# Queries' sums of squares in a fused decoder layer: transposes and VectorE sums in place of products with a column of ones

## The diff under test

The squares of a tile of queries are transposed by TensorE (112 partitions of queries, 128 free columns) into columns of the two turn banks that the slot's own transposes leave free: 376 to 503 beside the keys, 336 to 463 beside the probabilities. VectorE sums each pair of banks along the free axis into `q_ss`. This is done for one batch ahead of the keys' transposes and for the next one ahead of the probabilities', in slots 0, 1, 4 and 5 of each pair. The addition of epsilon moves from VectorE to GpSimd, and GpSimd's power is done for two batches at a time. The first four batches of the first pair are turned ahead of the slots, into the banks `y_ps` and `c_ps`. The bank `y_ps` no longer takes any sums, and the waits that this asked for are gone.

```diff
@@
         wv_hi, wv_lo = sb("wv_hi", [P, CC, PW], F32R), sb("wv_lo", [P, CC, PW], F32R)
         wo_hi, wo_lo = sb("wo_hi", [P, 2, D], F32R), sb("wo_lo", [P, 2, D], F32R)
         gain = env["gain"]
-        q_ms, q_scale = sb("q_ms", [P, 2, 2, HALF]), sb("q_scale", [P, 2, 2, HALF])
+        q_ss, q_ms, q_scale = (sb(n, [P, 2, 2, HALF]) for n in ("q_ss", "q_ms", "q_scale"))
         k_ss, k_ms, k_inv, sum_eps = (env[n] for n in "k_ss k_ms k_inv sum_eps".split())
         nat = sb("nat", [P, 2, 2, KT_N * CD], F32R)
         probs = sb("probs", [P, 2, 2, KV])
@@
         y_ps = ps("y_ps", [P, BANK])
 
         names = """wv_loaded wo_loaded pads_set wv_hi_done wv_lo_done wo_hi_done wo_lo_done
-            qss_ready qms_done q_scale_done
+            first_turned qss_done qms_done q_scale_done
             kT_ready kT_hi_done kT_lo_done scores_ready max_done bias_ready exp_done inv_done probs_done
             probsT_ready probsT_hi_done probsT_lo_done c_ready cT_hi_done cT_lo_done o_ready oT_hi_done oT_lo_done
             y_ready y_added nat_raw_1_loaded nat_hi_done nat_lo_done nat_0_stored nat_1_stored nat_0_loaded nat_1_loaded""".split()
@@
                 return None
             return 4 * (s // B) + p
 
-        def squares_after(s):
-
-            k = {0: 0, 4: 1}.get(s % B)
-            if s == 0 or k is None or 2 * (s // B) + k >= 2 * PAIRS:
+        def squares_in(s):
+
+            m = {0: 0, 1: 1, 4: 2, 5: 3}.get(s % B)
+            if s < HALF or m is None:
                 return None
-            return 2 * (s // B) + k
+            return HALF * (s // B) + m
+
+        def pair_of(x, m, n=2):
+
+            return x[0:T, m % HALF // 2, :, m % 2 * 2:m % 2 * 2 + n]
 
         def joined_in(s):
 
@@
             pool.memset(kT_hi[:, :, KV:KVP].bitcast(F32), 0.0).then_inc(sem["pads_set"], 1)
             pool.memset(kT_lo[:, :, KV:KVP].bitcast(F32), 0.0).then_inc(sem["pads_set"], 1)
 
-            def query_scale(i, k):
-
-                g = k % 2
-                hold(pool, sem["qms_done"], i, 2, k + 1)
-                hold(pool, sem["exp_done"], i, 2 * B, B * (k - 1))
-                pool.tensor_tensor(q_scale[0:T, g], q_ms[0:T, g], env["neg_half"][0:T, 0:2 * HALF].rearrange(
-                    "p (a b) -> p a b", a=2), ALU.pow).then_inc(sem["q_scale_done"], 1)
+            def query_scale(i, m, n=2):
+
+                pairs = n // 2
+                hold(pool, sem["qss_done"], i, B, 2 * (m + pairs))
+                pool.tensor_tensor(pair_of(q_ms, m, n), pair_of(q_ss, m, n), sum_eps[0:T, 0:1].unsqueeze(2).broadcast_to(
+                    [T, 2, n]), ALU.add).then_inc(sem["qms_done"], pairs)
+                hold(pool, sem["qms_done"], i, HALF, m + pairs)
+                hold(pool, sem["exp_done"], i, 2 * B, 2 * (2 * (m + pairs) - B))
+                pool.tensor_tensor(pair_of(q_scale, m, n), pair_of(q_ms, m, n), env["neg_half"][0:T, 0:2 * n].rearrange(
+                    "p (a b) -> p a b", a=2), ALU.pow).then_inc(sem["q_scale_done"], pairs)
 
             def set_consts():
 
@@
                     ln_power(pool, 0)
                 if s in (N - 2, N - 1):
                     first_low(pool, 1 if s == N - 2 else 3, "up_lo_g")
-                k = squares_after(s)
-                if k is not None:
-                    query_scale(i, k)
-
-            query_scale(0, 0)
+                m = squares_in(s)
+                if m is not None:
+                    query_scale(i, m)
+
+            query_scale(0, 0, HALF)
             run_slots(pool, slot, HEAD, 0, PAIRS)
 
             def up_low(u):
@@
                 hold(act, sem["q_ready"], i, 4, p + 1)
                 act.activation(qT_hi[:, h, g * HT:(g + 1) * HT], y_ps[:, 0:HT], ACT.Copy,
                                scale=gain[:, 0:1]).then_inc(sem["q_hi_done"], 1)
-                if h == 0:
-                    hold(act, sem["qss_ready"], i, 2, p // 2)
                 act.activation(q_sq[:, h, :], y_ps[:, 0:HT], ACT.Square).then_inc(sem["q_sq_done"], 1)
 
             def slot(s, i):
@@
                                          in1=qT_hi[:, h, cols].bitcast(F32), op0=ALU.mult,
                                          op1=ALU.subtract).then_inc(sem["q_lo_done"], 1)
 
-            def mean_squares(i, k):
-                hold(dve, sem["qss_ready"], i, 2, k + 1)
-                hold(dve, sem["q_scale_done"], i, 2, k - 1)
-                dve.tensor_scalar(q_ms[0:T, k % 2].rearrange("p a b -> p (a b)"), y_ps[0:T, 0:2 * HALF], XA_DH * RMS_EPS,
-                                  None, ALU.add).then_inc(sem["qms_done"], 1)
+            def square_sum(i, s, second):
+
+                m = squares_in(s)
+                if m is None:
+                    return
+                at = KT_N * T if second else KVP
+                hold(dve, sem["qms_done"], i, HALF, m + 1 - HALF)
+                dve.tensor_reduce(pair_of(q_ss, m)[:, :, second:second + 1].rearrange("p h b -> p (h b)"),
+                                  turn_ps[0:T, :, at:at + XA_DH], AX_X, ALU.add).then_inc(sem["qss_done"], 1)
+
+            def first_square_sums():
+
+                dve.wait_ge(sem["first_turned"], 1)
+                for h, bank in enumerate((y_ps, c_ps)):
+                    dve.tensor_reduce(q_ss[0:T, 0, h, :], bank[0:T, :].rearrange("p (b d) -> p b d", b=HALF), AX_X,
+                                      ALU.add).then_inc(sem["qss_done"], 2)
 
             def slot(s, i):
                 u = s - 3
@@
                     hold(dve, sem["kT_hi_done"], i, B, u + 1)
                     dve.tensor_tensor(kT_lo[:, :, 0:KV], turn_ps[:, :, 0:KV], kT_hi[:, :, 0:KV].bitcast(F32),
                                       ALU.subtract).then_inc(sem["kT_lo_done"], 1)
+                    square_sum(i, s, 0)
                 u = s - 5
                 if 0 <= u < N and tile_of(u) is not None:
                     t = tile_of(u)
@@
                     hold(dve, sem["bias_ready"], i, B, u)
                     dve.tensor_reduce(row_max[0:T, u % 2, :], scores_ps[0:T, :, 0:KV], AX_X, ALU.max).then_inc(sem["max_done"], 1)
                     hold(dve, sem["max_done"], i, B, u + 1)
-                    hold(dve, sem["q_scale_done"], i, 2, 2 * (u // B) + u % B // HALF + 1)
+                    hold(dve, sem["q_scale_done"], i, HALF, u // 2 + 1)
                     hold(dve, sem["exp_done"], i, 2 * B, 2 * (u - 1))
                     dve.scalar_tensor_tensor(out=bias[0:T, u % 2, :], in0=row_max[0:T, u % 2, :], scalar=-1.0,
                                              in1=q_scale[0:T, u % B // HALF, :, u % HALF], op0=ALU.mult,
@@
                     hold(dve, sem["probsT_hi_done"], i, B, u + 1)
                     dve.tensor_tensor(probsT_lo[0:KT], turn_ps[0:KT, :, 0:KT_N * T], probsT_hi[0:KT].bitcast(F32),
                                       ALU.subtract).then_inc(sem["probsT_lo_done"], 1)
+                    square_sum(i, s, 1)
                 u = s
                 if u < N:
                     hold(dve, sem["kinv_done"], i, B, u + 1)
@@
                 p = proj_after(s)
                 if p is not None:
                     queries_out(i, p)
-                k = squares_after(s)
-                if k is not None:
-                    mean_squares(i, k)
                 if s in (N - 2, N - 1):
                     first_low(dve, 0 if s == N - 2 else 2, "up_lo_v")
 
             dve.wait_ge(sem["gain_ready"], 1)
-            mean_squares(0, 0)
+            first_square_sums()
             run_slots(dve, slot, HEAD, 0, PAIRS)
 
             def up_low(u, *chunks):
@@
                                         c == 0, c == DC - 1)
                 mm.then_inc(sem["q_ready"], 1)
 
-            def sum_squares(i, k):
-
-                hold(pe, sem["q_sq_done"], i, 4, 2 * k + 2)
-                hold(pe, sem["q_lo_done"], i, 4, 2 * k + 2)
+            def turn_squares(i, s, second):
+
+                m = squares_in(s)
+                if m is None:
+                    return
+                at, b = KT_N * T if second else KVP, m % 2 * 2 + second
+                hold(pe, sem["q_sq_done"], i, 4, 4 * (m // HALF) + 2 * (m % HALF // 2) + 2)
                 for h in range(2):
+                    pe.transpose(turn_ps[0:T, h, at:at + XA_DH], q_sq[:, h, b * T:(b + 1) * T], ident[:])
+
+            def squares_taken(i, s, second):
+
+                m = squares_in(s)
+                if m is not None:
+                    hold(pe, sem["qss_done"], i, B, 2 * m + 1 + second)
+
+            def turn_first_squares():
+
+                pe.wait_ge(sem["q_sq_done"], 2)
+                pe.wait_ge(sem["q_lo_done"], 2)
+                for h, bank in enumerate((y_ps, c_ps)):
                     for b in range(HALF):
-                        at = h * HALF + b
-                        mm = pe.matmul(y_ps[0:T, at:at + 1], q_sq[:, h, b * T:(b + 1) * T], env["ones"][:, 0:1],
-                                       start=True, stop=True)
-                mm.then_inc(sem["qss_ready"], 1)
```

(25 more changed lines are left out.)

## The program it belongs to

```python
def rmsnorm(x, g, eps=EPS):
    var = jnp.mean(jnp.square(x), axis=-1, keepdims=True)
    return x * jax.lax.rsqrt(var + eps) * g
...
q = (hidden_states @ Wq).reshape(B, Sq, H, D)
k = (encoder_hidden_states @ Wk).reshape(B, Skv, H, D)
v = (encoder_hidden_states @ Wv).reshape(B, Skv, H, D)
q = rmsnorm(q, gq)
k = rmsnorm(k, gk)
scores = jnp.einsum('bqhd,bkhd->bhqk', q, k) * scale
attn = jax.nn.softmax(scores, axis=-1)
out = jnp.einsum('bhqk,bkhd->bqhd', attn, v)
out = out.reshape(B, Sq, H * D)
return out @ Wo
```

## Where the time went without the edit

| what | value |
|---|---|
| median of 3 runs | 1089.64 us (1089.12 to 1092.11) |
| the profiled execution's own time | 1097.23 us |
| its span in the trace | 1095.5 us |
| TensorE matmuls busy, whole span | 1045.8 us (95%) |
| VectorE busy, whole span | 687.0 us (63%) |
| ScalarE busy, whole span | 525.0 us (48%) |
| GpSimd busy, whole span | 512.7 us (47%) |
| from 165 to 780 us, most of the cross-attention | TensorE 606.86 us of 615, VectorE 413.70, ScalarE 312.43, GpSimd 283.69; granted clock 0.99 |
| products with ones (line 1822) in that stretch | 256 instructions, 27.9 us busy |

### Profiler output for the unedited kernel

The page is one execution under the profiler, slowest core; times in us unless marked ns, Lnnn a source line. Parts: engine busy times, 40 slices in busy tenths (PEclk is TensorE's granted clock), DMA queues, the critical chain, the costliest instruction groups (busy, mean ns, idle before and its releaser), DMA issues.

```text
span 1095.5 us, 20319 instructions
## 1 busy us (share of the span) xinstructions
PE 1045.8 (95%) x7134; PEld 931.0 (85%) x7134; DVE 687.0 (63%) x1406; ACT 525.0 (48%) x1033; POOL 512.7 (47%) x469
## 2 busy tenths in 40 slices
PE   6999888999999999999999999999998989999997
PEld 5866568899999999999999999999886877777786
DVE  4277765677666666666676666676675355455447
ACT  5355545555455454555545455545542245556510
POOL 0166756663533533533533533533473534555443
PEclk9999999999999999999999999999999989999999
DMA  8100104324333233233233233234210749999833
GB/s 282 63 30 1 58 16 144 143 103 144 110 113 109 90 113 105 92 114 109 92 110 112 86 112 108 93 111 142 90 74 1 295 144 387 382 380 389 337 112 110
DMA packets 44697, 153.46 MB, mean 140 GB/s; under 512 B 3704, under 2 KB 3704, under 8 KB 41568
## 3 DMA queue, kind: packets, MB, share of 16 engines
q1 hardware_dynamic: 42400, 145.38, 37.2%
q0 software_dynamic: 2240, 7.34, 2.0%
HBM read 130.04 MB, written 22.66 MB: 139 GB/s over the span
## 4 chain that ended last, share of the span: by engine, by line
PE 67%; POOL 6%; issue 5%; DVE 4%; ACT 2%; another core or an unknown queue 1%; POOLq 0%; DVEq 0%; ACTq 0%
PE ex_raw_ey_ps L2050 5%; PE xa_y_ps L86 5%; PE xa_y_ps L88 5%; PE xa_y_ps L87 5%; PE ex_raw_gu_ps L86 4%; PE ex_raw_gu_ps L88 4%; PE ex_raw_gu_ps L87 4%; PE xa_c_ps L1842 3%; PE xa_c_ps L1837 3%; PE xa_turn_ps L1873 3%; PE xa_c_ps L1838 3%; PE xa_turn_ps L1915 3%; PE front_k_ps L86 3%; PE xa_y_ps L1822 3%; PE front_k_ps L88 2%
## 5 line engine op out<-in xcount | busy, mean ns | idle before, releaser
L1478 DVE TENSOR_TENSOR xa_kT_lo<-xa_turn_ps,xa_kT_hi 128x750 fp32r<-128x750 f32 x63 | 59.2, 939 | 119.3 <-ACT xa_kT_hi L1301 119.3
L1196 POOL TENSOR_TENSOR k_ms<-k_ss,sum_eps 125x6 f32<-125x6 f32 x63 | 12.7, 201 | 249.3 <-DVE k_ss L1493 249.3
L1211 POOL TENSOR_TENSOR xa_probs<-xa_probs,xa_inv_sum 112x750 f32<-112x750 f32 x63 | 97.9, 1554 | 63.4 <-DVE xa_inv_sum L1527 63.4
L1837 PE MATMUL xa_c_ps<-xa_probsT_hi,xa_nat 125*128 125x224 f32 x384 | 92.7, 276 | 2.7 <-ACT xa_probsT_hi L1317 2.7
L1838 PE MATMUL xa_c_ps<-xa_probsT_hi,xa_nat 125*128 125x224 f32 x384 | 92.5, 274 | 0.0
L1199 POOL TENSOR_TENSOR k_inv<-k_ms,neg_half 125x6 f32<-125x6 f32 x63 | 83.5, 1326 | 8.3 <-POOL k_ms L1196 6.7
L1323 ACT ACTIVATE xa_probs<-xa_scores_ps,xa_bias,xa_q_scale 112x375 f32<-112x375 f32 x126 | 82.8, 662 | 8.5 <-DVE xa_bias L1503 5.6
L1297 ACT ACTIVATE front_k_sq<-front_k_ps 125x512 f32<-125x512 f32 x63 | 37.7, 598 | 95.9 <-PE front_k_ps L88 94.6
L1317 ACT CAST xa_probsT_hi<-xa_turn_ps 125x672 fp32r<-125x672 f32 x62 | 44.7, 721 | 80.1 <-PE xa_turn_ps L1915 80.1
L1837 PEld LDWEIGHTS xa_c_ps<-xa_probsT_hi,xa_nat 125*128 125x128 f32 x384 | 73.7, 192 | 3.6 <-issue 3.1
L86 PE MATMUL front_k_ps<-land_xa_wk_hi,land_xa_ctx 128*125 128x256 f32 x252 | 74.3, 295 | 1.0 <-DVE front_k_hat L1519 0.7
(11 more groups left out here) (364 smaller groups left out, 3481.5 us busy)
## 6 DMA issues: line engine op xcount, KB each, us to landing
xa_nat<-ctx_split SPq DMA_DIRECT2D x56, 750.0 KB
ex_raw_raw<-in_w_units SPq DMA_DIRECT2D x15, 1408.0 KB, 8.2
ex_raw_raw<-in_w_units SPq DMA_DIRECT2D x15, 768.0 KB
land_ex_raw<-in_w_units SPq DMA_DIRECT2D x8, 1408.0 KB, 8.7
land_ex_raw<-in_w_units SPq DMA_DIRECT2D x8, 768.0 KB, 8.0
ctx_split<-xa_nat SPq DMA_DIRECT2D x8, 750.0 KB
sorted_x<-ex_raw_y_sb SPq DMA_DIRECT2D x7, 768.0 KB, 10.5
ex_raw_x_nat<-sorted_x SPq DMA_DIRECT2D x21, 256.0 KB, 8.9
```

What stands on the lines that cost most here:

```text
L1211: pool.tensor_tensor(probs[0:T, u % 2], probs[0:T, u % 2], inv_sum[0:T, u % 2, :].unsqueeze(2).broadcast_to([T, 2, KV]), ALU.mult).then_in ...
L1478: dve.tensor_tensor(kT_lo[:, :, 0:KV], turn_ps[:, :, 0:KV], kT_hi[:, :, 0:KV].bitcast(F32), ALU.subtract).then_inc(sem["kT_lo_done"], 1)
L1837: pe.matmul(c_view[:, c], nat[0:KT, u % 2, 0, at], probsT_hi[0:KT, :, cols], start=(t == 0), stop=False)
```

## On the chip

The kernel after takes 1065.01 us (median of 4 executions, 1063.67 to 1065.30), the kernel before beside it 1090.28 us (1089.12 to 1092.11).

The account below looks back on a forecast made before the run. TensorE was taken to bound the stage from 165 to 780 us: 25.1 + 3.7 - 13.7, about 15 us off, less 3 to 4 us of stalls and under 1 us at the start, net about 12: 1077 us, range 1070 to 1087.

Parts of the forecast that it names:

- the direction: Whole kernel: faster at chance 0.84, within 0.3% at 0.08, slower at 0.08.
- The queue: TensorE, stage from 165 to 780 us: 25.1 us of products with ones go, 13.7 us of transposes come.
- The wait for the joined values: TensorE ahead of the product groups: waits for the joined values' low part go, 3.7 us.
- The price on VectorE: VectorE's sums, 25 us, delay the turned probabilities' low part: stalls of 3 to 4 us over 30 slots.
- The clock: TensorE in the stage from 165 to 780 us: the prediction has no term for its clock.
- The way to the other side: Reductions and two-step scale on GpSimd delay normalised keys 0.9 us a slot; 27 us back, about 1101 us; slower: 0.08.

## Afterwards

### Why the forecast had the direction and half of the size

**The queue: right.** The forecast took off 25.1 us for 256 one-column instructions (16 groups of eight products, two instructions each) and put on 13.7 us for 128 transposes. A transpose of squares cost 0.11 us in the trace after, 0.107 was taken.

**The wait for the joined values: too small.** The groups stood behind a wait of TensorE for the low part of the joined values, in whose bank they wrote. The forecast credited 3.7 us for it, the idle time of TensorE's matmuls. With the sums kept as products but moved to another bank, so that this wait alone was gone, a pair of heads took 80.50 us instead of 81.36, 6.5 us over the 7.5 pairs that the change acts on. The idle time of the weight loads, 6.1 us, was the better row: in slot 4 of a pair the weight load was idle 0.58 us where the matmul was idle 0.39, and in slot 0 it was idle 0.18 us where the matmul was not idle at all.

**The price on VectorE: size by luck, place wrong.** 3 to 4 us of stalls were expected ahead of the low part of the turned probabilities (0.1 to 0.2 us in each of 30 slots, which would be 3 to 6; the forecast's terms thus leave 10 to 12 us, where 12.6 were taken off). That wait came to 0.3 us, as in the kernel before. What was given back lies in part at the next slot's output, whose wait of 2.7 us in all, up to 0.5 at a time, is by the kernel's order for the low part of its weights, a split that VectorE reaches later. Per pair, 2 x 1.57 - 16 x 0.11 = 1.38 us of queue became 80.50 - 79.56 = 0.94 us, so 0.44 us a pair or 3.3 us was given back. With the sums cut to 2 of 128 columns a pair was 0.23 us shorter and the output's wait 1.3 us: half of what was given back is the sums' length. The other half was not traced further.

**The clock: the step that failed, a term left out.** The forecast counted every microsecond of the kernel before at the full clock. In its trace the granted clock falls to half for 3.4 us behind four groups of one-column products, each time in a slot in which TensorE had just waited for the joined values' low part, and such a fall makes a pair 1.59 us longer (82.95 instead of 81.36). Making those products 64 columns wide, with queue and waits unchanged, took the time from 1089.4 to 1080.9 us: 8.5 us (5 to 11 by the interval of the ratio) that the forecast had at nothing. Neither the wait nor the one-column products were enough alone. One-column groups put into the kernel after without the wait left the clock at 1.00 through the stage from 165 to 780 us; the same groups behind the wait brought six falls and a mean clock of 0.985 to 0.989. The kernel before with its products but without the wait had no falls behind them. The change takes away both, the wait and the one-column products. That the kernels without falls were merely lucky in the moments of their groups is unlikely: five executions with the wide products and ten with the groups alone have a mean clock of 0.996 to 0.999, twenty of the kernel before 0.987 to 0.995.

**The main cause, and the sum.** The gain has three causes of like size, and the forecast had no term for one of them, the clock. VectorE reduces the keys' squares once a slot, and the time from the first to the last of these reductions adds the causes up in the profiled executions: 634.1 us before (169.1 to 803.2), 627.7 with the products 64 columns wide (165.8 to 793.5), 620.5 with the one-column products but without the wait (165.4 to 785.9), 613.5 after (165.9 to 779.4). In the slots, then, 6.4 us are the clock, which fell behind four old groups; 7.2 are the wait in front of them (in slot 4 of the first two pairs it was 0.8 to 0.9 us, not 0.39); and 7.0 are the shorter queue net of what VectorE gives back. That is 20.5 us, and some 5 of the 25.3 us are left. They were not traced to a step of the kernel. About 2 of them came back with the width of the products (8.5 us in the whole time, 6.4 in the slots). Falls of the clock outside the groups may be the rest: the profiled execution of before has three, at 147.9, 806.7 and 878.4 us, the last beginning within the 5.2 us in which TensorE waited in the experts, and the one after has none before its last 3 us. The fall at 148 us also came in both kernels that had groups put back without the wait, and four of the other kernels had one or two between 781 and 834 us. Whether the change has a hand in these was not tried, and stays open.

**The way to the other side did not come.** The forecast's strongest way to a longer time was that the sums on VectorE and the two-step scale on GpSimd would push the scales and the normalised keys back by 0.9 us a slot, 27 us in all. TensorE's waits behind the step that normalises the keys were 1.0 us in all after, 0.7 before.

The Trainium skill, "TensorE: Matmul & The Clock Gate", Part 1, says that a gate sets TensorE's clock by how busy the engine has been of late. The falls behind a wait agree with that. The busy time read in stretches around the groups did not tell them apart, though: 3.01 of 3.40 us were busy ahead of the falls at 369.8 and 615.6 us, and as many around the group at 451.2 us, which had none.

### What to carry to other kernels

Before costing a change to TensorE's queue, read the granted clock in short stretches around the instructions in question and not only as a mean of the stage: a mean of 0.99 over 615 us hid four falls that cost 1.59 us each. A group of products with one moving column right behind a wait is worth moving or widening even where it costs no more queue time; here 64 columns instead of one, at the same number of instructions, was worth 8.5 us. And take TensorE's waits from the weight loads' rows as well as from the matmuls': here they said 6.1 and 3.7 us, and without the wait the slots took 6.5 to 7.2 us less.

### What was not expected of the hardware

A product of a tile of squares holds TensorE's queue for nearly the same time with 1, 64 or 128 columns: 64 columns left a pair at 81.34 us against 81.36 with one, and with two groups of 128 columns put into the kernel after a pair took 82.60 us against 82.28 with one column, 0.02 us a product.

The same wait and the same group do not bring a fall each time: in the kernel before four of the seven groups behind a wait of 0.39 us or more had one, in the kernel after with groups and wait put back six of fifteen, behind waits from 0.20 us. What decides between them was not found. Executions of the kernel before differ by 10 us (1083.3 to 1093.5) as their mean clock differs (0.995 to 0.987).

The 120 transposes inside the stage cost no clock: it stays at 1.00 from 165 to 780 us in the kernel after. The Trainium skill, "TensorE: Matmul & The Clock Gate", Part 4, says that a transpose does not count as work for the clock as a product does; with two transposes at a time between products, as here, the trace shows no harm from that.
